# Self attention in pairs of heads: scores on two row halves, values on two column halves, the products of probabilities and reciprocals on GpSimd

### Which function is being tuned?

```python
x = x + cross_attention(layernorm(x), ctx)
# self attention, on xl = layernorm(x): B = 4, N = 256, H = 16 heads of width 64
q, k, v = split_heads(xl @ w_qkv)                 # w_qkv: 256 x 3072
qn, kn = q / norm(q), k / norm(k)
scale = exp(min(logit_scale, log(100)))           # one per head
attn = softmax(einsum('bhid,bhjd->bhij', qn, kn) * scale, axis=-1)
out = einsum('bhij,bhjd->bhid', attn, v)
x = x + out.reshape(b, n, -1) @ w_out + b_out
x = x + experts(layernorm(x))
```

### Which lines change?

Self attention goes through 8 pairs of heads in place of 16 heads. The scores of a pair alternate between its two heads, which lie in rows 0 to 63 and 64 to 127, and write two banks; the values of a pair alternate between columns 0 to 63 and 64 to 127 of one bank. GpSimd multiplies the probabilities by the inverses, in place, in a ring of three pairs, where VectorE wrote them to a buffer of its own; VectorE copies the transposed probabilities of the odd head, ScalarE those of the even one. GpSimd adds the bias to x batch by batch, after the heads. Four products of the next batch, not two, stand in the drain. The product with w_out waits for the last pair's output only at its eighth term.

```diff
@@ -643,17 +642,19 @@
         nst = buf("nst", [P, 4, TB, 2 * HS])
         vv = buf("vv", [P, TB, INNER])
         qkT = buf("qkT", [P, 2 * INNER // P, T])
-        nmax = buf("snmax", [P, SR, TB])
-        total = buf("stotal", [P, 2, TB])
-        inv = buf("sinv", [P, 2, TB])
-        pr = buf("spr", [P, 2, TB, T])
-        pn = buf("spn", [P, SR, TB, T])
+        nmax = buf("snmax", [P, 4, TB])
+        total = buf("stotal", [P, 4, TB])
+        inv = buf("sinv", [P, 4, TB])
+        pr = buf("spr", [P, PAIR_RING, 2, TB, T])
         pT = buf("spT", [P, 2, TB, T])
         aT = buf("aT", [P, INNER // P, T])
         bank = ctx.enter_context(nc.psum_tensor("bank", [P, 8, 512], F32))
-        QKV, QT, SC, PT_, OUT = 1, 5, 0, 3, 5
-        EARLY_BANKS, LATE_BANKS = (0, 7), (5, 6)
-        PROJ = 7
+
+
+
+        QT, PT_, OUT, PROJ = 5, 4, 6, 4
+        EARLY_BANKS, LATE_BANKS = (4, 7), (5, 6)
+        G = HS // 2
 
         logit_in, bout_in = sem("logit_in"), sem("bout_in")
         scaled = sem("scaled")
...
@@ -696,8 +696,15 @@
         def _(pool):
             pool.wait_ge(bout_in, 16)
             pool.wait_ge(ln_step, LN_ALL)
-            nc.gpsimd.tensor_tensor(sb["x"][:, :, :], sb["x"][:, :, :],
-                                    bout[:, :].unsqueeze(1).to_broadcast([P, TT, D]), ALU.add).then_inc(biased, 1)
+            with pool.Fori(0, B) as b:
+                for h in range(HS):
+                    pool.wait_ge(inv_ready, HS * b + h + 1)
+                    p = pr[:, h // 2 % PAIR_RING, h % 2, :, :]
+                    nc.gpsimd.tensor_tensor(p, p, inv[:, h % 4, :].unsqueeze(2).to_broadcast([P, TB, T]), ALU.mult)\
+                        .then_inc(pn_ready, 1)
+                x = sb["x"][:, bass.ds(TB * b, TB), :]
+                nc.gpsimd.tensor_tensor(x, x, bout[:, :].unsqueeze(1).to_broadcast([P, TB, D]), ALU.add)\
+                    .then_inc(biased, 1)
 
         @block.scalar
         def _(act):
...
@@ -732,28 +738,37 @@
                     nc.scalar.copy(qkT[:, 2 * w:2 * w + 2, :],
                                    bank[:, QT + n % 3, :].rearrange("p (a t) -> p a t", a=2)).then_inc(qt_even, 1)
 
+                def exps(h):
+                    g, par = divmod(h, 2)
+                    act.wait_ge(max_ready, HS * b + h + 1)
+                    if g >= PAIR_RING:
+                        act.wait_ge(t_ready, HS * b + h - 2 * PAIR_RING + 1)
+                    for i in range(TB):
+                        last = nc.scalar.activation(pr[:, g % PAIR_RING, par, i, :],
+                                                    bank[:, 2 * (g % 2) + par, T * i:T * (i + 1)],
+                                                    ACT.Exp, bias=nmax[:, h % 4, i:i + 1],
+                                                    accum_out=total[:, h % 4, i:i + 1])
+                    last.then_inc(exp_done, 1)
+
                 copy_queries(0)
                 copy_queries(2)
-                for s in range(HS + TLAG):
-                    if s >= TLAG:
-                        h = s - TLAG
-                        act.wait_ge(t_ready, HS * b + h + 1)
-                        if h >= 2:
-                            act.wait_ge(pv_done, HS * b + h - 1)
-                        nc.scalar.copy(pT[:, h % 2, :, :],
-                                       bank[:, PT_ + h % 2, :].rearrange("p (j i) -> p j i", j=TB)).then_inc(t_copied, 1)
-                    if s < HS:
-                        act.wait_ge(max_ready, HS * b + s + 1)
-                        if s >= 2:
-                            act.wait_ge(pn_ready, HS * b + s - 1)
-                        for i in range(TB):
-                            last = nc.scalar.activation(pr[:, s % 2, i, :], bank[:, SC + s % SR, T * i:T * (i + 1)],
-                                                        ACT.Exp, bias=nmax[:, s % SR, i:i + 1],
-                                                        accum_out=total[:, s % 2, i:i + 1])
-                        last.then_inc(exp_done, 1)
-                    if s < 2:
-                        copy_queries(4 + 2 * s)
-                    if s == HS // 2:
+                for s in range(1, G + 2):
+                    if s <= G:
+                        exps(2 * (s - 1))
+                    if s == 1:
+                        copy_queries(4)
+                    if s >= 2:
+                        g = s - 2
+                        act.wait_ge(t_ready, HS * b + 2 * g + 1)
+                        if g >= 1:
+                            act.wait_ge(pv_done, G * b + g)
+                        nc.scalar.copy(pT[:, 0, :, :], bank[:, PT_, :].rearrange("p (j i) -> p j i", j=TB))\
+                            .then_inc(t_even, 1)
+                    if s <= G:
+                        exps(2 * (s - 1) + 1)
+                    if s == 1:
+                        copy_queries(6)
+                    if s == G // 2:
                         with act.If(b < B - 1):
                             act.wait_ge(qkv_ready, (NQK + NV) * (b + 1))
                             nc.scalar.copy(xbT[:, :, :], xnT[:, :, bass.ds(nc.s_assert_le(T * (b + 1), T * (B - 1)), T)])\
...
@@ -775,17 +790,17 @@
                 if 4 <= m < NQK + 4:
                     pe.wait_ge(qk_copied, NQK * b + m - 3)
                 for k in range(KT):
-                    mm = nc.tensor.matmul(bank[:, QKV + m % 4, :], xbT[:, k, P * t:P * (t + 1)],
+                    mm = nc.tensor.matmul(bank[:, m % 4, :], xbT[:, k, P * t:P * (t + 1)],
                                           wqkv[:, k, 512 * c:512 * (c + 1)], start=(k == 0), stop=(k == KT - 1))
                 mm.then_inc(qkv_ready, 1)
 
-            project(0, 0)
-            project(0, 1)
+            for m in range(4):
+                project(0, m)
             pe.wait_ge(ln_step, LN_ALL)
             turn_half(pe, nc, xn, [bank[:, i, :] for i in LATE_BANKS], ident[:, :], 1, turned)
             pe.wait_ge(turned_out, 2 * KT)
             with pe.Fori(0, B) as b:
-                for m in range(2, NQK + NV):
+                for m in range(4, NQK + NV):
                     project(b, m)
 
...
@@ -799,62 +814,73 @@
                                                      qk[:, t, P * (2 * w + a):P * (2 * w + a + 1)], ident[:, :])
                     mm.then_inc(qt_ready, 1)
 
-                def scores(s):
-                    if s >= SR:
-                        pe.wait_ge(exp_done, HS * b + s - SR + 1)
-                    r = slice(DH * (s % 2), DH * (s % 2 + 1))
+                def scores(g):
+
+                    if g >= 2:
+                        pe.wait_ge(exp_done, HS * b + 2 * g - 2)
                     for i in range(TB):
-                        mm = nc.tensor.matmul(bank[:, SC + s % SR, T * i:T * (i + 1)],
-                                              qkT[r, s // 2, P * i:P * (i + 1)], qkT[r, HS // 2 + s // 2, :],
-                                              start=True, stop=True, skip_group_check=True)
-                    mm.then_inc(s_ready, 1)
-
-                for n in range(6):
+                        for par in range(2):
+                            r = slice(DH * par, DH * (par + 1))
+                            mm = nc.tensor.matmul(bank[:, 2 * (g % 2) + par, T * i:T * (i + 1)],
+                                                  qkT[r, g, P * i:P * (i + 1)], qkT[r, G + g, :],
+                                                  start=True, stop=True, skip_group_check=True)
+                            if i == TB - 1:
+                                mm.then_inc(s_ready, 1)
+
+                def turn_probabilities(h):
+                    pe.wait_ge(pn_ready, HS * b + h + 1)
+                    if h == 0:
+                        pe.wait_ge(x_ready, b + 1)
+                    if h >= 2:
+                        pe.wait_ge(t_odd if h % 2 else t_even, G * b + h // 2)
+                    for j in range(TB):
+                        for i in range(TB):
+                            mm = nc.tensor.transpose(bank[:, PT_ + h % 2, T * j + P * i:T * j + P * (i + 1)],
+                                                     pr[:, h // 2 % PAIR_RING, h % 2, i, P * j:P * (j + 1)], ident[:, :])
+                    mm.then_inc(t_ready, 1)
+
+                def values(g):
+
+                    pe.wait_ge(t_even, G * b + g + 1)
+                    pe.wait_ge(t_odd, G * b + g + 1)
+                    if g >= 2:
+                        pe.wait_ge(o_copied, G * b + g - 1)
+                    for j in range(TB):
+                        for par in range(2):
+                            h = 2 * g + par
+                            mm = nc.tensor.matmul(bank[DH * par:DH * (par + 1), OUT + g % 2, 0:T],
+                                                  vv[:, j, DH * h:DH * (h + 1)], pT[:, par, j, :],
+                                                  start=(j == 0), stop=(j == TB - 1), skip_group_check=True)
+                    mm.then_inc(pv_done, 1)
+
+                for n in range(4):
```

(139 more changed lines are left out.)

### Where does the old version spend its time?

How to read it: one execution, slowest core, us unless ns; L and a number is a source line. 1 busy time by engine, 2 the same in 40 slices (tenths; PEclk the granted TensorE clock), 3 DMA queues, 4 the chain that set the end, 5 groups by cost and what they waited for, 6 DMA issues and landing times. The chain is left out here.

```text
span 1526.3 us, 33234 instructions
## 1 busy us (share of the span) xinstructions
PE 1352.1 (89%) x9018; PEld 657.6 (43%) x9019; DVE 1075.1 (70%) x2028; ACT 1145.6 (75%) x4602; POOL 254.7 (17%) x283
## 2 busy tenths in 40 slices
PE   4399999999999999999999999969999999965993
PEld 3133333343333343333344333335555555553762
DVE  6298888888888878888888888876455454541223
ACT  1399999999999999999999999966545455511221
POOL 3032222222222212222222222210000000002001
PEclk9599999999999999999999999998999999876996
DMA  6954344334434433443443344314000000051112
GB/s 142 210 101 70 69 76 76 69 55 83 69 69 76 76 58 67 83 69 69 76 73 65 63 82 70 69 52 173 1 0 0 0 0 0 0 214 54 34 34 76
DMA packets 75670, 103.93 MB, mean 68 GB/s; under 512 B 9040, under 2 KB 66640, under 8 KB 73296
## 3 DMA queue, kind: packets, MB, share of 16 engines
q1 hardware_dynamic: 74832, 101.16, 32.7%
q0 software_dynamic: 768, 2.10, 0.5%
HBM read 43.72 MB, written 6.03 MB: 33 GB/s over the span
## 5 line engine op out<-in xcount | busy, mean ns | idle before, releaser
L322 ACT ACTIVATE pr<-ps,nmax 128x256 f32<-128x256 f32 x2048 | 932.9, 1252 | 52.8 <-DVE nmax L513 52.7
L322 ACT ACTIVATION_READ_ACCUMULATOR pr<-ps,nmax 128x1 f32 x2048 | 874.6, 986 | 0.0
L513 DVE TENSOR_REDUCE nmax<-ps 128x2 f32<-128x512 f32 x1024 | 690.7, 688 | 140.9 <-PE ps L356 131.8
L356 PE MATMUL ps<-q_stacked,ks 96*128 (+1 forms) x2048 | 405.4, 280 | 83.8 <-DMA ks<-kp 22.6
L356 PEld LDWEIGHTS ps<-q_stacked,ks 96*128 96x128 bf16 x2048 | 134.0, 98 | 480.8 <-ACT pr L322 352.7
L366 PE MATMUL po<-pr,vs 128*32 128x256 f32 x4096 | 323.5, 391 | 4.7 <-POOL vs L282 4.7
L282 POOL TENSOR_TENSOR vs<-v,inv 128x256 f32<-128x256 f32 x128 | 79.3, 620 | 629.1 <-DVE inv L519 608.8
L340 PE MATMUL pp<-cT,wk 128*128 128x256 f32 x512 | 162.2, 402 | 11.1 <-DMA bv<-bv_dram 9.5
L345 PE MATMUL pp<-wv,cT 128*128 128x256 f32 x512 | 154.9, 386 | 0.0
L366 PEld LDWEIGHTS po<-pr,vs 128*32 128x32 f32 x4096 | 82.7, 108 | 109.0 <-issue 93.6
L750 ACT ACTIVATE spr<-bank,snmax 128x256 f32<-128x256 f32 x128 | 59.4, 469 | 75.1 <-DVE snmax L935 75.0
(11 more groups left out here) (144 smaller groups left out, 1082.6 us busy)
## 6 DMA issues: line engine op xcount, KB each, us to landing
ks<-kp SPq DMA_DIRECT2D x384, 128.0 KB, 4.2
cT<-ctxT_dram SPq DMA_DIRECT2D x32, 512.0 KB, 3.3
fc<-fc_dram SPq DMA_DIRECT2D x8, 1024.0 KB, 12.5
pj<-pj_dram SPq DMA_DIRECT2D x8, 1024.0 KB, 11.8
q_stacked<-qp SPq DMA_DIRECT2D x12, 256.0 KB, 14.5
wqkv<-wqkv_dram SPq DMA_DIRECT2D x1, 3072.0 KB, 32.2
sorted_x<-wout SPq DMA_DIRECT2D x5, 384.0 KB, 29.2
xs<-sorted_x SPq DMA_DIRECT2D x15, 128.0 KB, 2.1
```

The lines of the kernel that those rows point to most:

```text
L322: last = nc.scalar.activation(pr[:, par, h, :], ps[:, (2 * g + half) % SRING, i, :], ACT.Exp, bias=nmax[:, par, h:h + 1], accum_out=total[ ...
L356: mm = nc.tensor.matmul(ps[:, local % SRING, i, :], ks[:, parity, h, P * (jt % JC):P * (jt % JC + 1)], sb["q"][:, h, bass.ds(q0, T)], star ...
L513: nc.vector.tensor_reduce(nmax[:, jt % 2, 2 * hp:2 * hp + 2], ps[:, local % SRING, :, :], AX.X, ALU.max, negate=True).then_inc(max_ready, 1)
```

### How long did it take before?

| | before |
|---|---|
| median of 3 runs | 1528.78 us |
| profiled execution, its own time | 1528.15 us |
| its span | 1526.3 us |
| one batch of self attention, 1140 to 1217 us | 77.0 us |
| in it TensorE, matmul busy | 74.35 us |
| in it ScalarE busy | 41.13 us |
| in it VectorE busy | 40.04 us |
| in it GpSimd busy | 0.00 us |
| in it TensorE's granted clock | 1.00 of full speed |

### Faster or slower?

The kernel now needs 4.4% less time.

The kernel after the change took 1459.01 us (median of 4 runs, 1457.37 to 1461.32), against 1525.63 us for the kernel before beside it (4 runs, 1521.82 to 1530.68): ratio 0.9562, 95% interval 0.9526 to 0.9599. The profiled execution took 1458.31 us, its span is 1456.2 us. By the medians the gain is 66.6 us; the two profiled executions, which the rest of this document compares, lie 70.1 us apart.

The account below looks back on a forecast made before the run. TensorE was taken to bound the changed stage. 8 x (5.3 - 3.5) = 14.4 us a batch, 58 us in four, less about 1 us a batch for filling, gave 1474 us, range 1460 to 1494.

Parts of the forecast that it names:

- The mechanism: Self attention heads: TensorE sets the pace, row and column halves run side by side, a pair needs 3.3 us, not 5.3.
- The pair's price in the sum: Steady part of a self attention batch: 3.3 to 3.6 us a pair, 3.5 in the middle, in place of 5.3.
- the chain of copy, reciprocal, product and transposes: Odd head of each pair: this sequence takes about 2.8 to 3 us with its handoffs, close to TensorE's pace.
- the nearly full VectorE: Each pair of heads: two maxima of 0.69 us, with copies and reciprocals about 2.8 us on VectorE.
- GpSimd's product: Probabilities times reciprocals on GpSimd: 1.2 us for a head of 512, 2.4 us a pair.
- Filling and draining: Batch start and end: filling the shorter pipeline takes back about 1 us a batch; products moved into the drain only change place.
- The rival: Self attention pairs: no overlap, GpSimd out of step, 5.3 us plus 0.4 us wait, 13 us in all, 1542 us; slower 0.03.
- Neighbours in the queue: TensorE's queue: a pair's two heads, never neighbours before, become neighbours on different halves and so should run side by side.

### Why was the prediction right in kind and forecast too small a gain?

It forecast 1474 us, 1460 to 1494 us; the time is 1459.01 us. Two steps of its sum failed: the price of a pair of heads, reckoned at 3.5 us where it measured 3.27 us, and the granted clock of the kernel before, which it put at nothing.

**The main cause.** The scores of two heads that lie on different row halves of TensorE's array run side by side, and so do the values of two heads on different column halves. A pair of heads takes 3.27 us in place of 5.30 us, 32 pairs take 65 us less, and the kernel went from 1525.63 to 1459.01 us. With both heads of a pair put on the same half, which leaves out the odd heads' outputs but no work, a pair took 4.82 us and the kernel 1532.81 us, no faster than before the change. Part of this median goes with a lower granted clock; the two best of its ten executions took 1514.2 us, 55 us over the kernel after, of which the pairs make 32 x (4.82 - 3.27) = 50 us. The 2.03 us of a pair are:

| | us a pair | from |
|---|---|---|
| two heads' transposes, scores and values in one group each (three changes of kind of work, not six) | 0.48 | 5.30 before, 4.82 on the same half |
| scores of two row halves side by side | 0.85 | 1.92 on the same half, 1.07 after |
| values of two column halves side by side | 0.86 | 1.87 on the same half, 1.01 after |
| transposes that now wait a little | -0.15 | 1.03 on the same half, 1.18 after |

The Trainium skill, TensorEngine Tiling (Array Packing), Tiling Modes, says that different tiles can execute weight loads and products in parallel, and that a change of tiling mode drains the engine. The first agrees with the 1.92 us that became 1.07 us; for the second, the groups with both heads on one half are 0.13 to 0.20 us shorter than two groups of single heads each, which fits a price at each change; no run changed the number of changes alone.

**The mechanism: right.** The prediction said that TensorE sets the pace, that both kinds of halves would overlap, and that a pair costs TensorE 3.3 us. It measured 3.27 us. That these agree so closely is in part luck: the transposes were reckoned at 1.16 us, take 1.03 us where they wait for nothing (both heads on one half), and came to 1.18 us by a wait for GpSimd that the 3.3 us did not have.

**The pair's price in the sum: wrong, a mis-sized term.** The sum did not take TensorE's 3.3 us but 3.5 us, since it held the chain of copy, reciprocal, product and transposes (estimated at 2.8 to 3 us) and the nearly full VectorE (2.8 us) able to delay it. In the trace TensorE is busy 3.26 us of 3.26 us; the chain costs no more than the 0.15 us in the transposes. VectorE is busy 2.55 us of it. GpSimd's product took 1.04 us a head, where 1.2 us were reckoned. 0.23 us in 32 pairs is 7.4 us; this alone would have left the time inside the range.

**The granted clock: left out of the sum, the largest term missed.** In these traces TensorE's granted clock is at one of two levels, 2.4 GHz or half of it. The kernel before, as profiled, spent 13.9 and 13.5 us at half clock among the first heads of two batches, which cost 11.7 us; the kernel after has 1.4 us of such loss. The difference, 10.3 us, is no saving of work, and it belongs to these two executions: in a second trace of the kernel before one of the two stretches was absent and the span 7.3 us shorter. Whether the change makes such stretches rarer is not shown. The prediction read a batch in which the clock was 1.00 throughout and took it four times; in the same trace the clock is 0.93 from 1062.5 to 1140 us and 0.84 from 1294 to 1360 us.

**Filling and draining: about as said.** The shorter pipeline was to give back 1 us a batch, 4 us in all; the 65.0 us of the 32 pairs and the 10.3 us of the clock, less the 73.1 us that the stretch from the first scores to the last sum became shorter, leave 2.2 us. In batch 2, at full clock in both traces, TensorE's idle time grew from 2.74 to 3.71 us, the 1 us that was reckoned. But its busy time fell by 17.4 us, 1.2 us more than the 16.24 us of its eight pairs, so that the batch gained 16.5 us; what the 1.2 us are was not taken apart. The net loss is in the last batch, which gained 13.4 us beside the clock. It has no products of a next batch to put into its drain, and TensorE waits there; timeline of TensorE after:

```profile
1270.31 1.08 PE L851 MATMUL bank<-spT,vv 128*64 128x256 f32 x8 [0.83 <-ACT spT L765]
1271.33 1.43 PE L838 MATMUL bank<-ident,spr 128*128 128x128 f32 x8
1273.59 1.08 PE L851 MATMUL bank<-spT,vv 128*64 128x256 f32 x8 [0.83 <-issue]
```

**The start of the stage: not foreseen.** The first scores came 5.2 us later. Four products of the first batch now stand ahead of the second round of transposes, and the fifth waits for ScalarE to copy the first. ScalarE has the copies of these transposes first in its own order, and so begins the copy of the first product only at 1038.76 us; timeline of TensorE after:

```profile
1035.09 1.04 PE L115 MATMUL bank<-ident,xn 128*128 128x128 f32 x8
1039.39 2.33 PE L793 MATMUL bank<-wqkv,sxbT 128*128 128x512 f32 x3 [3.27 <-ACT qk L727]
```

and the windows view right behind the wait:

```profile
1040.00:1045.00 5.00, 5.00 (x9) 2.04 (x8) 2.62 (x4) 3.45 (x8) 0.00 (x0) 0.66 1.01 421
```

This wait of 3.27 us stands where the kernel before waited 0.90 us, so it is 2.4 us of the 5.2 us. Behind it the granted clock was at half for 3.4 us: the 32 records that follow took 15.5 us, where 40 of them took 17.2 us at full clock before, 1.7 us too long. Another 0.75 us was there ahead of the stage, at the end of cross attention, which the change does not touch (its last product starts at 1017.08 us in place of 1016.33 us). The small rest was not taken apart, and no run moved the products back.

**The balance.** A gain of 57.6 - 4 us was reckoned, which from 1528.78 us makes 1475 us, not quite the 1474 us that were forecast; 7.4 for the pair, 10.3 for the clock among the heads, 1.8 for the filling, less 5.2 at the start, and 2.2 in the experts stage, which the change does not touch, make the 70.1 us between the spans. It is luck that the unforeseen start took back half of what the clock gave; without it the time would have lain 5 us further below the range.

**The rival: did not come.** It had the pair at 5.3 us with an exposed wait of 0.4 us, 1542 us in all, if the halves did not overlap and GpSimd fell out of step. The halves did overlap. Without overlap, with both heads on one half, the median was 1532.81 us, but a pair then took 4.82 us, not 5.3 us, and TensorE did not wait. Nor did GpSimd fall out of step: it is busy 2.06 us of a pair's 3.27 us. With the products back on VectorE instead, the kernel took 1480.06 us, as VectorE then needs 3.90 us a pair.

**Neighbours in the queue: not needed.** The prediction laid the gain to the two heads of a pair becoming neighbours in TensorE's queue. With the products of a group issued one head after the other the time stayed at 1459.91 us, and the second head's records still began 13 ns behind the first's. Here the same group and different halves were enough.

### What carries over to other kernels?

When products use half the rows or half the columns of the array, put two independent ones on different halves into one group, with nothing of another kind between them; their order inside the group did not matter here, and the group of two heads took the time of one (1.07 us of scores against 1.06 us). Then count what every other engine does in the shorter period before expecting the gain: here VectorE, left with the products of probabilities and reciprocals, needed 3.90 us against TensorE's 3.27 us and kept 21 us of it. Before multiplying one batch's price by their number, look at the granted clock of each.

### What did the runs show of the hardware that was not expected?

- A product on one half started ahead of products on the other half that had been issued before it. With the scores of a pair issued head by head, the second head's first record started 13 ns after the first head's first, where the last of that head's four records started only at 751 ns. The Trainium skill, TensorE: Matmul & The Clock Gate, in The mechanism of its Part 3, has products start and end strictly in program order; across the two halves the starts measured here differ from that, and on one half (0, 321, 537, 753 ns and so on) they agree.
- TensorE's granted clock fell to half among the first heads of a batch, after transposes and scores with waits of 0.4 to 0.7 us between them, in two batches of four in one trace of the kernel before and in one of four in the other. The same waits stand in the first trace's batches 2 and 3, where it stayed at 1.00. With both heads on one half it fell in three batches, and eight executions of ten took 16 to 25 us more than the best, at a mean clock of 0.933 to 0.939 in place of 0.951. In the five traces in which the halves ran side by side no stretch at half clock among the heads is longer than 7 us. Why it falls there was not isolated by any run.
